# B and C projections as seven block products in place of eight

**Profile.** One profiled execution on the slowest core, in us unless ns is written; L12 is line 12 of the kernel. 1 busy time (PEld: TensorE's weight loads), 2 busy tenths in 40 slices (PEclk: granted clock), 3 DMA queues, 4 the chain that ended last, 5 costly groups with the idle time before them and its releaser, 6 DMA issues.

```text
span 1374.5 us, 26844 instructions
## 1 busy us (share of the span) xinstructions
PE 1322.1 (96%) x10510; PEld 820.4 (60%) x10517; DVE 959.7 (70%) x2665; ACT 656.1 (48%) x1297; POOL 358.5 (26%) x455
## 2 busy tenths in 40 slices
PE   8999999999999999999999999999999997999985
PEld 3447645676457665586456764576655863567643
DVE  2526797587874788667975878747886679747772
ACT  4534543645445652545436454455625454363313
POOL 3006301361105301162012611054010720125130
PEclk9999999999999999999999999999999998999998
DMA  8004001220003100320012200032003300131010
GB/s 283 0 14 127 24 9 50 63 83 31 27 25 92 53 32 27 85 84 18 15 50 63 83 31 27 25 79 66 31 27 73 96 17 16 50 63 52 31 51 4
DMA packets 56909, 71.51 MB, mean 52 GB/s; under 512 B 8264, under 2 KB 43464, under 8 KB 56784
## 3 DMA queue, kind: packets, MB, share of 16 engines
q1 hardware_dynamic: 50768, 63.45, 15.8%
q0 software_dynamic: 6016, 6.35, 1.8%
HBM read 51.61 MB, written 18.11 MB: 51 GB/s over the span
## 4 chain that ended last, share of the span: by engine, by line
PE 88%; DVE 7%; issue 2%; ACT 1%; DMA 1%; POOL 0%; POOLq 0%; SPq 0%; DVEq 0%
PE ps L1646 47%; PE ps L1830 8%; PE ps L1718 4%; PE ps L1766 4%; PE ps L1970 2%; PE ps L1729 2%; PE ps L1980 2%; PE ps L1708 2%; PE ps L1781 2%; PE ps L1738 2%; PE ps L1935 2%; PE ps L1901 1%; PE ps L1749 1%; PE ps L1664 1%; PE ps L1634 1%
## 5 line engine op out<-in xcount | busy, mean ns | idle before, releaser
L1646 PE MATMUL ps<-xT,wb_s 128*128 128x512 f32 x512 | 233.3, 602 | 3.6 <-ACT xT L783 3.6
L1646 PE MATMUL ps<-xT,wc_s 128*128 128x512 f32 x512 | 225.4, 593 | 0.0
L1646 PEld LDWEIGHTS ps<-xT,wc_s 128*128 128x128 f32 x512 | 96.1, 190 | 112.3 <-issue 111.9
L1646 PEld LDWEIGHTS ps<-xT,wb_s 128*128 128x128 f32 x512 | 94.2, 191 | 113.4 <-issue 104.8
L1203 DVE TENSOR_TENSOR Mt<-ps,Eg 128x512 f32<-128x512 f32 x128 | 82.4, 686 | 106.5 <-ACT Eg L834 80.4
L1110 DVE SCALAR_TENSOR_TENSOR xT<-xc,cols_s,xT 128x512 f32<-128x512 f32 x192 | 134.8, 748 | 2.7
L1646 PE MATMUL ps<-hT,wx_s 128*128 128x512 f32 x256 | 117.6, 603 | 2.1 <-ACT hT L741 2.1
L1646 PE MATMUL ps<-hT,wz_s 128*128 128x512 f32 x256 | 112.8, 593 | 0.1
L1830 PE MATMUL ps<-CT,xT 128*128 128x256 f32 x512 | 111.9, 379 | 0.9 <-DVE xT L1294 0.9
L808 ACT ACTIVATE BT<-ps 128x512 f32<-128x512 f32 x64 | 37.9, 593 | 152.0 <-PE ps L1646 152.0
L1830 PEld LDWEIGHTS ps<-CT,xT 128*128 128x128 f32 x512 | 97.2, 190 | 17.8 <-issue 5.0
(11 more groups left out here) (301 smaller groups left out, 2459.5 us busy)
## 6 DMA issues: line engine op xcount, KB each, us to landing
EC<-carry_scratch SPq DMA_DIRECT2D x32, 512.0 KB, 9.0
xr<-x SPq DMA_DIRECT2D x8, 1024.0 KB, 8.8
x_scratch<-xr SPq DMA_DIRECT2D x32, 256.0 KB, 2.1
out<-EC SPq DMA_DIRECT2D x32, 256.0 KB, 2.1
BT<-x SPq DMA_DIRECT2D x7, 1024.0 KB, 5.8
modrow<-mod_scratch SPq DMA_DIRECT2D x8, 512.0 KB, 5.9
w_s<-w SPq DMA_DIRECT2D x2, 1024.0 KB, 11.5
BT<-x SPq DMA_DIRECT2D x2, 512.0 KB, 5.8
```

The costliest lines, as they stand in the source:

```text
L1646: ins = t_.matmul(bank[:, :], w[:, k, m * P:(m + 1) * P], rhs[:, k, half * HALF:(half + 1) * HALF], start=k == 0, stop=k == nk - 1)
```

**Old kernel.**

| | before |
|---|---|
| median of 3 runs | 1377.66 us (1374.58 to 1378.58) |
| the profiled execution: time and span | 1374.58 us, span 1374.5 us |
| TensorE busy, records | 1322.1 us (96%), 10510 |
| VectorE busy | 959.7 us (70%) |
| ScalarE busy | 656.1 us (48%) |
| GpSimd busy | 358.5 us (26%) |
| chain that ended last, by engine | TensorE 88%, VectorE 7%, issue 2% |
| chain that ended last, by line | L1646 (all projections) 47% |

**Computes.**

```python
x = jax.nn.silu(_causal_conv(x, conv_w, conv_b))         # (8, 1024, 512)
b = (x @ Wb.T).reshape(bsz, seq, HEADS, STATE)           # 512 -> 8 heads x 64 states
c = (x @ Wc.T).reshape(bsz, seq, HEADS, STATE)
dt = jax.nn.softplus(x @ Wdt.T + b_dt)
y = _ssd_scan(x.reshape(bsz, seq, HEADS, HEAD_DIM), b, c, dt, -jnp.exp(log_a))
...
# norm, gate with silu(z), output projection, residual; then layernorm, top-k routing of
# 127 tokens, attention and feed-forward on these, scatter into the gated rest
```

**Patch.** The weights [Wb; Wc] and the tokens of a half are each seen as 2x2 blocks: rows B and C by channels 0-255 and 256-511, and channels by two quarters of 256 tokens. Seven products of 512x256 by 256x256 replace the eight. The weights are combined once on GpSimd (`S1` to `S4`), and the token blocks per half batch on GpSimd (`x_half_sums`, four sums of 128x512). Each product is made in two groups of two 128-state tiles, one PSUM bank each. The first product is copied by ScalarE into another bank; the second product accumulates onto the copy, later products accumulate onto the first bank between drains. Two of the four output blocks are completed by an addition on VectorE (`bc_add`). To make room, the output weights are loaded anew for each batch, `h2` and the token sums share `hT`, and the mask copies go from VectorE to ScalarE. The second norm and the row additions (`base`) move behind the feed-forward steps, and VectorE's and GpSimd's orders are adapted. The core of the diff:

```diff
-        wc_s = sb("wc_s", [P, KC, INNER])
+        ws_s = sb("ws_s", [P, 5, KD, INNER])
         wdt_s = sb("wdt_s", [P, KC, 32])
-        wo_s = sb("wo_s", [P, KC, D])
...
+        def x_sums(b):
+
+            rows = zs[:, 0:2, :] if b == NB - 1 else hT[:, :, :]
+            return rows.rearrange("p k (i n) -> p (k i) n", i=2).rearrange("p i (k n) -> p i k n", k=KD)
+
+        def quarter(half, first):
+
+            o = half * HALF + (0 if first else HALF // 2)
+            return slice(o, o + HALF // 2)
+
+        W11, W12 = wb_s[:, 0:KD, :], wb_s[:, KD:KC, :]
+        W22, S1, S2, S3, S4 = (ws_s[:, i, :, :] for i in range(5))
...
+        bc_order = [(J_P(0, p, g), 2 * (p in (2, 5, 3)) + g) for p in (1, 2, 6, 7, 5, 4, 3) for g in range(2)]
+        bc_order += [(J_P(1, 1, 0), 0), (J_P(1, 1, 1), 1), (J_DT, 3), (J_P(1, 2, 0), 2), (J_UT, 3), (J_P(1, 6, 0), 0),
+                     (J_P(1, 2, 1), 2), (J_CUM, 3), (J_P(1, 6, 1), 1), (J_P(1, 7, 0), 0), (J_P(1, 5, 0), 2),
+                     (J_P(1, 7, 1), 1), (J_P(1, 3, 0), 2), (J_P(1, 4, 0), 0), (J_P(1, 5, 1), 2), (J_L, 3), (J_R, 0),
+                     (J_P(1, 4, 1), 1), (J_P(1, 3, 1), 2)]
...
+            def weight_sums():
+
+                pool.wait_ge(wload2, 16 * len(mixer_loads))
+                g.tensor_tensor(S1, S3, W22, ALU.add).then_inc(weights_summed, 1)
+                pool.wait_ge(weights_summed, 1)
+                g.tensor_tensor(S2, S1, W11, ALU.subtract).then_inc(weights_summed, 1)
+                g.tensor_tensor(S3, W11, S3, ALU.subtract).then_inc(weights_summed, 1)
+                pool.wait_ge(weights_summed, 2)
+                g.tensor_tensor(S4, W12, S2, ALU.subtract).then_inc(weights_summed, 1)
+
+            def x_half_sums(b, half):
+
+                t, n = x_sums(b), 4 * half
+                x11, x12 = (xT[:, 0:KD, quarter(half, first)] for first in (True, False))
+                x21, x22 = (xT[:, KD:KC, quarter(half, first)] for first in (True, False))
+                if half:
+                    pool.wait_ge(*proj.full(b, J_P(0, 4, 1)))
+                elif b < NB - 1:
+                    pool.wait_ge(*proj.full(b, J_Z(1, 3)))
+                elif later(b):
+                    pool.wait_ge(gd_ready, at(gd_ready, b - 1, 8))
+                pool.wait_ge(xT_ready, at(xT_ready, b, KC * half + 2))
+                g.tensor_tensor(t[:, 0], x12, x11, ALU.subtract).then_inc(x_summed, 1)
+                pool.wait_ge(x_summed, at(x_summed, b, n + 1))
+                pool.wait_ge(xT_ready, at(xT_ready, b, KC * half + 4))
+                g.tensor_tensor(t[:, 1], x22, t[:, 0], ALU.subtract).then_inc(x_summed, 1)
+                g.tensor_tensor(t[:, 2], x22, x12, ALU.subtract).then_inc(x_summed, 1)
+                pool.wait_ge(x_summed, at(x_summed, b, n + 2))
+                g.tensor_tensor(t[:, 3], x21, t[:, 1], ALU.subtract).then_inc(x_summed, 1)
...
-            def bc_copies(b, half, ms):
-                for m in ms:
-                    q = J_BC[half][m]
-                    act.wait_ge(*proj.full(b, q))
-                    a.activation((BT if m < KC else CT)[:, half, m % KC, :], proj.bank(q)[:, :], ACT.Copy
-                                 ).then_inc(proj.drained[q % 4], 1)
+            def bc_copy(b, half, p, g):
+
+                q = J_P(half, p, g)
+                act.wait_ge(*proj.full(b, q))
+                if p == 1:
+                    to = J_P(half, 2, g)
+                    act.wait_ge(*proj.prev(b, to))
+                    a.activation(proj.bank(to)[:, :], proj.bank(q)[:, :], ACT.Copy).then_inc(proj.drain(q), 1)
+                    return
+                a.activation((BT if p in (2, 6) else CT)[:, half, 2 * g:2 * g + 2, quarter(0, p in (2, 4))],
+                             proj.bank(q)[:, :].rearrange("p (m n) -> p m n", m=2), ACT.Copy
+                             ).then_inc(proj.drain(q), 1)
...
+            def bc_add(b, half, p, g):
+
+                q, prior = J_P(half, p, g), J_P(half, {5: 7, 3: 6}[p], g)
+                dve.wait_ge(*proj.full(b, q))
+                dve.wait_ge(*proj.read(b, prior))
+                dst = (CT if p == 5 else BT)[:, half, 2 * g:2 * g + 2, quarter(0, False)]
+                v.tensor_tensor(dst, dst, proj.bank(q)[:, :].rearrange("p (m n) -> p m n", m=2), ALU.add
+                                ).then_inc(proj.drain(q), 1)
...
+            def bc_product(b, half, p, g):
+
+                q = J_P(half, p, g)
+                pe.wait_ge(*proj.prev(b, q))
+                t = x_sums(b)
+                if p == 2:
+                    pe.wait_ge(*proj.read(b, J_P(half, 1, g)))
+                if p in (1, 2):
+                    pe.wait_ge(xT_ready, at(xT_ready, b, KC * half + 2 * p))
+                    rhs = xT[:, KD * (p - 1):KD * p, quarter(half, True)]
+                elif p == 3:
+                    rhs = xT[:, KD:KC, quarter(half, False)]
+                else:
+                    n = {5: 1, 6: 2, 7: 3, 4: 4}[p]
+                    pe.wait_ge(x_summed, at(x_summed, b, 4 * half + n))
+                    rhs = t[:, n - 1]
+                w = {1: W11, 2: W12, 3: S4, 4: W22, 5: S1, 6: S2, 7: S3}[p]
+                for i in range(2):
+                    m = 2 * g + i
+                    for k in range(KD):
+                        ins = t_.matmul(proj.bank(q)[:, i * HALF // 2:(i + 1) * HALF // 2], w[:, k, m * P:(m + 1) * P],
+                                        rhs[:, k, :], start=p in (1, 5) and i + k == 0, stop=True,
+                                        skip_group_check=p not in (1, 5) or i + k > 0)
+                ins.then_inc(proj.fill(q), 1)
...
-                bc_proj(b, 0, (0, 1, 2))
+                if f is None:
+                    pe.wait_ge(weights_summed, 4)
+                for p in (1, 2):
+                    bc_product(b, 0, p, 0)
+                    bc_product(b, 0, p, 1)
+                bc_product(b, 0, 6, 0)
                 if f is not None:
                     ffn_rank(f)
-                bc_proj(b, 0, (3,))
+                bc_product(b, 0, 6, 1)
                 if f is not None:
                     ffn_idx(f)
-                bc_proj(b, 0, (4, 5, 6, 7))
-                dt_proj(b)
+                for p in (7, 5, 4, 3):
+                    bc_product(b, 0, p, 0)
+                    bc_product(b, 0, p, 1)
+                bc_product(b, 1, 1, 0)
+                bc_product(b, 1, 1, 1)
                 if f is not None:
                     pe.wait_ge(hn_ready, at(hn_ready, f, 1))
                     ffn_turn(f, F_HNT, hn)
+                dt_proj(b)
+                if f is not None:
                     ffn_mask(f)
-                bc_proj(b, 1, (0,))
+                bc_product(b, 1, 2, 0)
                 dt_cols(b)
                 if f is not None:
                     ffn_qkv(f)
                     ffn_msel(f)
-                bc_proj(b, 1, (1,))
+                bc_product(b, 1, 6, 0)
+                bc_product(b, 1, 2, 1)
                 decay_sums(b)
                 if f is not None:
                     ffn_qT(f)
-                bc_proj(b, 1, (2,))
+                bc_product(b, 1, 6, 1)
                 if f is not None:
                     ffn_scores(f)
-                bc_proj(b, 1, (3, 4))
+                bc_product(b, 1, 7, 0)
+                bc_product(b, 1, 5, 0)
+                bc_product(b, 1, 7, 1)
+                bc_product(b, 1, 3, 0)
+                bc_product(b, 1, 4, 0)
                 if f is not None:
                     ffn_AT(f)
-                bc_proj(b, 1, (5,))
+                bc_product(b, 1, 5, 1)
                 if f is not None:
                     ffn_av(f)
                 decay_rows(b)
                 if f is not None:
                     ffn_wo(f)
-                bc_proj(b, 1, (6,))
-                bc_proj(b, 1, (7,))
+                bc_product(b, 1, 4, 1)
+                bc_product(b, 1, 3, 1)
```

The code that stands around these pieces changes with them:

```diff
 # VectorE, batch(b, f)
+                if f is not None:
+                    ffn_scores(f, (0, 1))
+                bc_add(b, 1, 5, 0)
+                if f is not None:
+                    ffn_scores(f, (2, 3))
+                bc_add(b, 1, 3, 0)
...
+                bc_add(b, 1, 3, 1)
+                if f is not None:
+                    for i, j in enumerate(BASE_ORDER):
+                        base(f, j, i)
                 scan(b, last)
```

More of the change, by code:

```diff
@@ L398, in adaln_block, with ring @@
[L398 to L404, removed]
+        def ring(name, banks, order, order_last):
+            jobs = [sum(i == k for _, i in order) for k in range(4)]
+            return Ring(banks, order, order_last, [sig(f"{name}_filled{k}", jobs[k]) for k in range(4)],
+                        [sig(f"{name}_drained{k}", jobs[k]) for k in range(4)])
@@ new lines, in adaln_block, with J_H, J_X, J_Z @@
+        J_DT, J_UT, J_CUM, J_L, J_R = "DT", "UT", "CUM", "L", "R"
+        def J_H(half, k):
+            return "H", half, k
+        def J_X(half, m):
+            return "X", half, m
```

(71 more changed lines are left out.)

378 lines of the change are left out of this document (223 added, 155 removed).

**Forecast.** TensorE was taken to bound the kernel where the change acts. About 62 us saved, less 18 for waits, less 7 for the weight sums, gave some 37 us: 1341 us, range 1322 to 1364.

**After the run.** Slower: a run takes 1.3% more time than it did.

| | after |
|---|---|
| median of 4 runs | 1395.59 us (1390.74 to 1399.17); before, in the same job, 1377.75 us |
| ratio to the kernel before | 1.0134, 95% interval 1.0105 to 1.0163: slower, by less than 2% |
| the profiled execution: time and span | 1396.70 us, span 1395.0 us |
| TensorE busy, records | 1292.6 us (93%), 11278 |
| VectorE busy | 1044.8 us (75%) |

TensorE is busy 29.5 us less, and the span is 20.5 us longer. So TensorE stands idle 50 us more: 102.4 us in place of 52.4 us.

A forecast was written before the change was run, and what follows sets the result against it.

The forecast's parts named there:

- TensorE's own saving: B and C projections: 1792 records of 256 columns take 392 to 401 us against 458.7, 57 to 67 us less.
- Room ahead of the scan: From 583 to 598 us VectorE had 6.77 us busy, so the row additions moved there would fit.
- Waits of 1.5 to 3 us a batch: Half-size bank filling and draining, and feed-forward latency with TensorE arriving earlier, take back 1.5 to 3 us a batch.
- 5 to 10 us once for the weight sums: Before the first product, the weight sums cost 5 to 10 us once.
- The additions from PSUM: On VectorE, eight additions a batch at about 0.69 us add 5.5 us, less two mask copies given to ScalarE.
- The other side: VectorE, full in the projection stretch, delays ranking, softmax and first masked scores over 8 us a batch: about 1390 us; slower 0.08.

The follow-up runs named there:

- both causes removed: New kernel with second norm and row additions back in the projection stretch, and GpSimd's token sums cut to 8 of 256 columns: 1344.61 us, ratio 0.9758.

**Why the prediction was wrong.**

The prediction was 1341 us, within 1322 to 1364, and faster at 0.88; measured were 1395.59 us against 1377.75, a ratio of 1.0134 (1.0105 to 1.0163).

**The main cause.** The forecast counted room on VectorE ahead of the scan that wasn't there in time. The change puts VectorE's row additions of the batch before (twelve operations of 128x512) directly in front of the scan. In a batch in the middle of the run they held VectorE from 581.9 to 594.9 us, at 0.7 us each first and up to 1.7 us beside GpSimd's carry columns. TensorE waited 4.8 us for the first weighed tokens that come behind them (31.7 us in all, 3.3 before) and then ran about 4 us at a mean granted clock of 0.57. With these rows put back among the projections, and nothing left out, the kernel took 1365.0 us against 1375.6 for the kernel before: 10.5 us faster instead of 17.8 us slower. With only the rows moved ahead of the scan in the kernel before, and the eight products kept, it took 1393.9 us: 18.3 us slower than the kernel before, without any of the new products.

**The second cause.** GpSimd's sums of token blocks run beside VectorE's ranking comparisons and slow those of them that read two tensors from SBUF, from 346 to 491 ns. TensorE waited 17.4 us in all for the ranking, 3.2 before. With the sums cut to 8 of 256 columns, so nearly all of their work left out, the wait was 3.8 us and the kernel took 1383.4 us, some 10 us less than the new kernel; with the rows back as well it took 1344.6 us, 33.0 us faster than the kernel before. The Trainium skill says in "SBUF — State Buffer", section "SBUF: two separate sides", that the two engines lock one pair of ports and that a VectorE operation with two SBUF inputs takes part in this, against a GpSimd operation that reads SBUF. The trace agrees: the comparison with one tensor input, which also ran beside the sums, stayed at 1146 ns.

**Step by step.**

- *TensorE's own saving, forecast at 57 to 67 us.* Right in kind, too large in size. Eight products took 458.7 us, seven took 420.9 us in the new kernel and 412.4 us (204.8 + 119.0 + 59.2 + 29.4) in the kernel with both causes removed, so 38 and 46 us. The error was the price of 219 ns for a 256-column record, read from another group; here it was 412.4/1792 = 230 ns. TensorE's whole busy time agrees: with both causes removed it was 1271.8 us against 1322.1 before, at the same granted clock of 0.991, so 50.3 us less.
- *Room ahead of the scan.* This step failed. I read it from 6.77 us of VectorE's work in 15, a mean over a stretch that holds the scan's start. What counted was the free time before its first masked scores, from 578.7 to 589.3 us in the kernel before, 10.6 us. The new kernel has only 8.3 us of it (581.3 to 589.6 us), and puts in one addition and the rows. At 0.69 us an operation these would be 9 us, some 0.7 us too long; beside GpSimd's carry columns they took 13.6 us, 5.3 us too long. So by these rows most of the overrun is the slowing beside GpSimd, which the sum had at nothing; no run takes it away and leaves the rows in their place.
- *Waits of 1.5 to 3 us a batch, 18 us in all.* Far too small: TensorE was idle 50 us more, 6 us a batch.
- *The clock.* It was not in the sum. The mean granted clock fell from 0.991 to 0.971. The account closes with it: the span grew by 20.5 us, which is 50.0 us more idle time less 29.5 us of busy time; of the 50.3 us saved with both causes removed, 20.8 us of busy time had come back. Most of it is half-clock work: windows of 1 us over the whole span put about 24 us more on the lower clock than in the kernel before (an estimate), and with the rows cut to 8 columns the same instructions were busy 14.8 us less and the clock was 0.987. The Trainium skill, "TensorE: Matmul & The Clock Gate", section "What's actually happening", says that the engine's clock is set by how busy it has lately been, 1.2 GHz after idling and 2.4 GHz when busy; the windows behind the waits agree (a mean of 0.57 behind 4.8 us of waiting in the new kernel, and 0.50 behind 2.0 us in the kernel with the rows moved alone).
- *5 to 10 us once for the weight sums.* Not seen: no wait for them stands among TensorE's waits, and the first product waited 3.2 us for ScalarE's `xT`, as a projection did before.
- *The additions from PSUM.* They were named as a burden and are a small one: cut to 8 columns, which takes away 33 of their 45 us, they gave back about 6.5 us, and 26.8 of the 31.7 us of waiting ahead of the scan stayed. The last one of a batch keeps the scan's first products waiting, 7.3 us in all against 0.7 before.
- *The other side.* The prediction's way to a slower kernel was that VectorE, with its additions and slower beside GpSimd, delays the ranking, the softmax and the first masked scores, for about 1390 us. For the ranking that is what happened; for the first masked scores it named the additions and not the rows' new place. It had a chance of 0.08.

With both causes removed (and so with the sums' work left out) the terms came to 50 us saved against 62, 19 us of added idle time against 18, and nothing against 7 for the start: 1344.6 us, near the forecast of 1341. So the forecast priced a kernel whose rows stay where they were and whose sums slow nobody.

What stays open: why the sums give 22.5 us once the rows are back and only 10 us before; how much of the rows' cost is their place and how much GpSimd's carry columns beside them; and the full sums in a better place, which was not tried, since the runs without their cost leave their work out.

**What to carry to other kernels.**

Work taken from the bounding engine pays only as far as everything that it waits for still comes in time, so before a change that shortens its queue, look at each place where it takes a result from another engine and compare the free time ahead of that place with what is moved or added there; a mean busy share over the stretch doesn't show it. When a change needs a buffer and so moves unrelated work, time that move alone: here it cost 18.3 us, as much as the whole loss. Price what is moved by what the other engines do beside it in the new place: the row additions took 0.7 us each alone and up to 1.7 us beside GpSimd. And where a wait of TensorE lowers its clock, add the work behind it at half clock.

**What the runs showed of the hardware.**

- A single wait of 2.0 us on TensorE was followed by some 3 us at the lower clock level of 1.2 GHz (granted 0.50 from 603 to 606 us in the kernel with the rows moved alone), and one of 4.8 us by about 4 us at a mean of 0.57 (597 to 601 us in the new kernel). Behind a wait of 1.5 us for the ranking it was 0.57 as well (522 to 526 us), though not behind each: with the rows put back, three of six such waits were followed by a lower clock. So in these traces the loss behind a wait, 1.5 to 2 us by these windows (an estimate), did not grow with its length.
- Contention between VectorE and GpSimd is mutual. A row operation of 128x512 took 0.69 us while GpSimd stood idle and 1.64 us beside it (583.4 and 588.5 us in the new kernel). GpSimd's own 128x512 products took 1459 ns in the mean with the rows beside some of them, and 1278 ns with the rows back among the projections.
- Halving the moving columns of a float32 product kept nearly all of its rate: along the chain that ended last, eight records of 256 columns took 1.73 us (with both causes removed) and eight of 512 took 3.44 us (the kernel before), with a weight load of 190 ns for each. By groups it was 230 against 448 ns a record.
